# A letter table for each engine's program, and the normalisation pass on ScalarE

**Profile.** One profiled execution on the slowest core, in us unless ns is written; L12 is line 12 of the kernel. 1 busy time (PEld: TensorE's weight loads), 2 busy tenths in 40 slices (PEclk: granted clock), 3 DMA queues, 4 the chain that ended last, 5 costly groups with the idle time before them and its releaser, 6 DMA issues.

```text
span 557.5 us, 13278 instructions; the slowest of 8 cores (547.1 to 557.5 us)
## 1 busy us (share of the span) xinstructions
PE 453.5 (81%) x4598; PEld 421.0 (76%) x4598; DVE 443.3 (80%) x1323; ACT 385.5 (69%) x888; POOL 194.5 (35%) x247
## 2 busy tenths in 40 slices
PE   3839979799699979979888778788779877988857
PEld 3739868699588878978878677677679766877847
DVE  2768998969889978988878999998885989678322
ACT  2337787588567668678667778787777877876513
POOL 2352412433444344425435323232344224411410
PEclk9966587889989979989989988998899989998959
DMA  6586761320230220220210413140411303000000
GB/s 179 152 150 177 154 141 42 88 66 6 54 96 20 68 67 2 59 76 1 69 47 2 106 30 96 30 110 16 108 27 52 96 12 95 15 21 1 1 20 19
DMA packets 56001, 35.88 MB, mean 64 GB/s; under 512 B 6016, under 2 KB 52096, under 8 KB 55936
## 3 DMA queue, kind: packets, MB, share of 16 engines
q1 hardware_dynamic: 51760, 27.44, 19.2%
q10 hardware_dynamic: 4176, 7.60, 5.5%
HBM read 13.53 MB, written 1.05 MB: 26 GB/s over the span
## 4 chain that ended last, share of the span: by engine, by line
PE 48%; DVE 25%; ACT 10%; issue 9%; DMA 4%; POOL 3%; SPq 1%; DVEq 0%; ACTq 0%; PEldq 0%; POOLq 0%
PE PT L935 9%; PE T L893 9%; PE T L895 8%; PE T L894 8%; DVE PL L711 5%; PE SC L924 4%; DVE xhat L738 4%; PE T L975 3%; PE AV L951 3%; DVE PR L691 3%; DVE bn L722 2%; ACT PR L569 2%; ACT hf L613 2%; DVE nmax L685 2%; PE T L873 2%
## 5 line engine op out<-in xcount | busy, mean ns | idle before, releaser
L556 ACT ACTIVATE PH<-PT 128x512 f16<-128x512 f32 (+1 forms) x208 | 117.0, 563 | 49.5 <-PE PT L935 48.5
L711 DVE TENSOR_TENSOR PL<-PT,PH 128x512 f16<-128x512 f32 (+1 forms) x208 | 133.8, 643 | 14.6 <-ACT PH L556 14.5
L935 PE MATMUL PT<-ident,PR 128*128 128x128 f32 x768 | 131.0, 294 | 14.0 <-DVE PL L711 10.8
L569 ACT ACTIVATE PR<-PR,nmax 128x256 f32<-128x256 f32 (+1 forms) x288 | 123.2, 479 | 5.2 <-DVE nmax L691 4.4
L935 PEld LDWEIGHTS PT<-ident,PR 128*128 128x128 f32 x768 | 97.1, 153 | 23.9 <-issue 19.2
L924 PE MATMUL SC<-KS,QS 96*128 96x256 bf16 (+1 forms) x416 | 82.6, 283 | 14.1 <-DMA KS<-parts 8.9
L893 PE MATMUL T<-XH,WH 128*128 128x256 f32 x232 | 76.8, 331 | 2.5 <-DVE XL L744 1.7
L951 PE MATMUL AV<-V,PH 128*128 128x49 bf16 x768 | 71.0, 190 | 7.8 <-DVE osum L704 7.7
L691 DVE CUSTOM_DVE_ANT_0 PR<-SC,mask_add 128x256 f32<-128x256 f32 x160 | 60.7, 416 | 13.7 <-PE SC L924 13.5
L894 PE MATMUL T<-XL,WH 128*128 128x256 f32 x232 | 70.4, 303 | 0.0
L895 PE MATMUL T<-XH,WL 128*128 128x256 f32 x232 | 70.0, 302 | 0.0
(11 more groups left out here) (131 smaller groups left out, 1105.9 us busy)
## 6 DMA issues: line engine op xcount, KB each, us to landing
QS<-parts SPq DMA_DIRECT2D x156, 64.0 KB, 2.8
KS<-parts SPq DMA_DIRECT2D x156, 64.0 KB, 2.7
X<-weights ACTq DMA_DIRECT2D x17, 256.0 KB, 4.6
ctx_tok<-ctx_in SPq DMA_DIRECT2D x9, 256.0 KB, 3.1
spare<-weights ACTq DMA_DIRECT2D x6, 256.0 KB, 5.1
hf<-weights ACTq DMA_DIRECT2D x6, 256.0 KB, 3.6
X<-x SPq DMA_DIRECT2D x5, 256.0 KB, 4.7
mask_add<-mask SPq DMA_DIRECT2D x5, 256.0 KB, 2.8
```

The costliest lines, as they stand in the source:

```text
L556: act.activation(PH[j % RING_T][:, blocks(a), :], PT[j % 2][:, blocks(a), :], ACT.Copy).then_inc(sem("p_high"), 1)
L569: ins = act.activation(probs, scored, ACT.Exp, bias=nmax[:, j % RING_P, qt:qt + 1], scale=-1.0)
L711: dve.tensor_tensor(PL[j % RING_T][:, at, :], PT[j % 2][:, at, :], PH[j % RING_T][:, at, :], ALU.subtract).then_inc(sem("p_low"), 1)
L935: ins = pe.transpose(PT[j % 2][:, block_of(kc, qt), :], PR[:, j % RING_P, qt, kc * P:(kc + 1) * P], ident[:, :])
```

**Timings so far.**

- median of 3 runs: 558.24 us (557.0 to 559.37)
- profiled execution: 559.26 us, span of its slowest core 557.5 us
- spans of the eight cores: 547.1 to 557.5 us
- TensorE matmul busy: 453.5 us (81%)
- VectorE busy: 443.3 us (80%)
- ScalarE busy: 385.5 us (69%)
- GpSimd busy: 194.5 us (35%)
- chain that ended last, by engine: PE 48%, DVE 25%, ACT 10%, issue 9%, DMA 4%

**Task.**

```python
# layer 0
h = x + self_attn(layer_norm(x, g1, be1), mask)           # key mask
h = h + memory @ Wg.T + bg
y = h + relu(layer_norm(h, g2, be2) @ W1.T + b1) @ W2.T + b2
# layer 1
z = y + block_sparse_self_attn(layer_norm(y, n1_g, n1_b)) # causal; blocks kept by the router
z = z + cross_attn(layer_norm(z, n2_g, n2_b), memory)
out = z + relu(layer_norm(z, n3_g, n3_b) @ ff_w1.T + ff_b1) @ ff_w2.T + ff_b2

def layer_norm(x, g, b):
    m = mean(x); v = mean((x - m) ** 2)
    return (x - m) * rsqrt(v + 1e-5) * g + b
```

**Patch.** Each engine gets a table of letters, one letter per step. A letter names a line of work (on TensorE s for scores, t for turns, a for products, u for weight units, b for build pieces, f for the pieces behind an attention), and `in_order` takes the next step of that line. The order inside a line is the schedule's as before; how the lines are merged is now the engine's own table. On ScalarE the hidden layer's two steps, and on VectorE, ScalarE and GpSimd statistics, normalisation and transposes, are lines of their own. The pass that makes `xhat` goes from VectorE to ScalarE, as x * rstd + shift with shift = -mean * rstd; GpSimd makes the shift with two more operations. Some waits are added where the common order had kept things apart (a start product's bank, the context's halves, row 0, the o_tok buffer). The schedule's slots still give the order inside each line; the context's transposes, the gate and the router have offsets of their own in it.

```diff
+ORDER = {
+    "tensor": (
+        "uuuubbbuubububbubussbsbstsutbststabatusbatatbusustaasatsuatstaustassaatstsuttasastuaastttsaasasatbts"
...
+    "scalar": (
+        "wuuwwuntuwuwbuwuuwwwbubwuwuwnuwtwuueubwhweehehehbehweuuuhwhwbuuwuwewweheuhehuwheehuewuhheueewhuehhuh"
...
+    "vector": (
+        "unuutubuuuububunuutmmuumbmlmlmmlublluuullummbuusmmlmluslmulmlmuumlmlsmlmululmlusunmmllmsmlmtttmllbml"
...
+    "gpsimd": (
+        "nbrbknkbbboboornorkobnnborrfbffoofkobnonbnfbrffookfbonbonrforbffofobnnbrobffofforobnrbnofboffrfobonr"
...
-def unit_slot(n):
-
-    return FIRST_UNITS[n] if n < len(FIRST_UNITS) else UNIT_START + int((n - len(FIRST_UNITS)) * UNIT_SLOTS)
-
-
-TENSOR_ORDER = ["scores", "pieces", "turn", "products"]
...
+ACTS = {"tensor": ("tr", "trc", "tro", "q", "qk", "v", "outg", "out", "up", "down", "rkeys", "rhidden", "rscores"),
+        "scalar": ("norm", "tr", "trc", "tro", "qk", "v", "up", "rhidden"),
+        "vector": ("stats", "tr", "trc", "tro", "qk", "v", "out", "down3", "rsums", "rmeans", "rmask"),
+        "gpsimd": ("mask", "stats", "row", "qk", "v", "up")}
+IN_HALVES = ("v", "outg", "out", "up0", "up1", "up2", "up3", "down0", "down1", "down2", "down3")
...
+def line_of(engine, name, stage):
+
+    if engine != "tensor":
+        for start, letter in (("tr", "t"), ("stats", "n"), ("norm", "n"), ("row", "r"), ("mask", "k")):
+            if name.startswith(start):
+                return letter
+    return "b" if stage in ("build0", "build1", "build2", "route") else "f"
...
             if n:
                 eng.wait_ge(sem(f"bank{bank}_freed"), n)
+            elif bank < 2:
+                eng.wait_ge(sem("start_read"), len(START_PRODUCTS))
...
-        def stream(first_steps, last_steps, piece):
-
-            for slot in range(FIRST_SLOT, LAST_SLOT + 1):
-                for step, lag in first_steps:
-                    if 0 <= slot - lag < HEADS:
-                        step(slot - lag)
-                for name, stage_name, b in pieces_at(slot):
-                    piece(name, stage_name, b)
-                for step, lag in last_steps:
-                    if 0 <= slot - lag < HEADS:
-                        step(slot - lag)
+        def in_order(engine, lines):
+
+            done = dict.fromkeys(lines, 0)
+            for letter in ORDER[engine]:
+                step, each = lines[letter]
+                step(*each[done[letter]])
+                done[letter] += 1
+
+        heads = [(j,) for j in range(HEADS)]
+        groups = [(GROUP * n + GROUP - 1,) for n in range(HEADS // GROUP)]
+        units = [(u, n) for n, u in enumerate(UNITS)]
...
                     pool.tensor_scalar_add(veps[i % 2][:, :], mv[i % 2][:, :, 1], EPS).then_inc(sem("veps_made"), 1)
+                    pool.tensor_scalar_mul(less_mean[i % 2][:, :], mv[i % 2][:, :, 0], -1.0)
                     pool.wait_ge(sem("veps_made"), i)
                     pool.tensor_tensor(rstd[i % 2][:, :], veps[i % 2][:, :], mhalf[:, :], ALU.pow).then_inc(sem("rstd_made"), 1)
+                    pool.wait_ge(sem("rstd_made"), i)
+                    pool.tensor_tensor(shift[i % 2][:, :], less_mean[i % 2][:, :], rstd[i % 2][:, :],
+                                       ALU.mult).then_inc(sem("shift_made"), 1)
...
             def piece(name, k, b):
-                if name == "unit":
-                    if b + AHEAD < len(UNITS):
-                        load_unit(b + AHEAD)
-                    split_high(k, b)
+                if name.startswith("norm"):
+                    i = count(STATS, (f"stats{name[4]}", k, b))
+                    act.wait_ge(sem("shift_made"), i)
+
+                    place = NORMS.index((name, k, b))
+                    if place:
+                        old, old_k, old_b = NORMS[place - 1]
+                        act.wait_ge(*product(f"tr{old[4]}", old_k, old_b))
+                    for t in range(TT):
+                        ins = act.activation(xhat[:, t, :], X[b][:, t, :], ACT.Identity, bias=shift[i % 2][:, t:t + 1],
+                                             scale=rstd[i % 2][:, t:t + 1])
+                    ins.then_inc(sem("xhat_made"), 1)
                 elif name.startswith("tr"):
 
                     act.wait_ge(*product(name, k, b))
+                    place = count(CONTEXTS, (name, k, b)) - 1 if name == "trc" else 0
+                    if place:
+                        _, old_k, old_b = CONTEXTS[place - 1]
...
+            def hidden_sum(name, k, b):
+                n = HIDDEN.index((name, k, b))
+                act.wait_ge(*product(name, k, b))
+
+                if not n:
+                    act.wait_ge(sem("w_low"), last_staged(3))
+                if n:
+                    act.wait_ge(sem("h_low"), n - (is_last(k, b) and name != "up0"))
+                if is_last(k, b) and name == "up1":
+                    act.wait_ge(*product("tro", k, b))
+                h = hidden(name, k, b)
+                for j in range(KC):
+                    at = BCOL[f"up{FFN_OF[k]}_{name[2]}"] + j
+                    ins = act.activation(h[:, j, :], bank(name, k, b)[:, j, :], ACT.Relu, bias=bcol[:, at:at + 1])
+                ins.then_inc(freed(name, k, b)[0], 1)
+
+            def hidden_high(name, k, b):
+                n = HIDDEN.index((name, k, b))
+
+                if n >= 2:
+                    act.wait_ge(sem("down_part"), n - 1)
+                act.wait_ge(*freed(name, k, b))
+                act.activation(hh[n % 2][:, :, :], hidden(name, k, b)[:, :, :], ACT.Copy).then_inc(sem("h_high"), 1)
+
             for n in range(AHEAD):
                 load_unit(n)
-            stream([(high, SPLIT_LAG), (exps, EXP_LAG)], [], piece)
+            in_order("scalar", {"h": (high, heads), "e": (exps, heads), "w": (load_unit, [(n,) for n in range(AHEAD, len(UNITS))]),
+                                "u": (split_high, units), "b": (piece, pieces_of("scalar", "b")),
+                                "t": (piece, pieces_of("scalar", "t")), "n": (piece, pieces_of("scalar", "n")), "f": (hidden_sum, HIDDEN), "g": (hidden_high, HIDDEN)})
...
+                if name.startswith("stats"):
                     i = count(STATS, (name, k, b))
                     xn = X[b]
                     x_ready(dve, int(name[5]), b)
+                    if i > 2:
+                        dve.wait_ge(sem("xhat_made"), i - 2)
...
                     ins.then_inc(sem("moments_made"), 1)
-                elif name.startswith("norm"):
-                    i = count(STATS, (f"stats{name[4]}", k, b))
-                    xn = X[b]
-                    dve.wait_ge(sem("rstd_made"), i)
-
-                    place = NORMS.index((name, k, b))
-                    if place:
-                        old, old_k, old_b = NORMS[place - 1]
-                        dve.wait_ge(*product(f"tr{old[4]}", old_k, old_b))
-                    for t in range(TT):
-                        ins = dve.tensor_scalar(xhat[:, t, :], xn[:, t, :], mv[i % 2][:, t, 0:1], rstd[i % 2][:, t:t + 1],
-                                                ALU.subtract, ALU.mult)
...
+            in_order("vector", {"s": (sums, groups), "m": (minimum, heads), "l": (low_half, heads), "u": (split_low, units)}
+                     | {x: (piece, pieces_of("vector", x)) for x in "btnf"})
...
             pe.wait_ge(sem("ones_set"), 2)
-            steps = dict(scores=(scores, 0), turn=(turn, TURN_LAG), products=(products, AV_LAG))
-            for slot in range(FIRST_SLOT, LAST_SLOT + 1):
-                for what in TENSOR_ORDER:
-                    if what == "pieces":
-                        for name, stage_name, b in pieces_at(slot):
-                            for half in range(2):
-                                piece(name, stage_name, b, half)
-                    elif 0 <= slot - steps[what][1] < HEADS:
-                        steps[what][0](slot - steps[what][1])
+            def halves(letter):
+                return [(*x, half) for x in pieces_of("tensor", letter) for half in range(1 + (x[0] in IN_HALVES))]
+
+            in_order("tensor", {"s": (scores, heads), "t": (turn, heads), "a": (products, heads),
+                                "u": (start_product, [x for x in units if x[0] in SP_OF]),
+                                "b": (piece, halves("b")), "f": (piece, halves("f"))})
...
```

More of the change, by code:

```diff
@@ L78 @@
 ROW_NORM = {"ffn0": 0, "mid": 2, "ffn1": 3}
-OFFSETS = dict(build=-2, norm=1, tr=2, q0=4, qk0=4, v=6, q1=8, qk1=9, mask=10, trc=7, tro=6, out=8, stats1=8,
-               norm1=9, tr1=10, up0=12, up1=13, down0=14, up2=15, down1=16, up3=17, down2=19, down3=21)
+OFFSETS = {'build': -2,
+ 'norm': 1,
+ 'tr': 2,
+ 'q0': 4,
+ 'qk0': 4,
+ 'v': 6,
+ 'q1': 8,
+ 'qk1': 9,
+ 'mask': 10,
+ 'trc': 7,
+ 'tro': 6,
+ 'outg': 8,
+ 'out': 8,
+ 'stats1': 8,
+ 'norm1': 9,
+ 'tr1': 10,
+ 'up0': 12,
+ 'up1': 13,
+ 'down0': 14,
+ 'up2': 15,
+ 'down1': 16,
+ 'up3': 17,
+ 'down2': 19,
+ 'down3': 21,
+ 'trc2': 1,
+ 'router': 3}
@@ new lines @@
```

(160 more changed lines are left out.)

16 lines of the change are left out of this document (4 added, 12 removed).

**Predicted.** TensorE and VectorE were taken to bound the kernel's middle together, neither saturated, so the order in which engines meet decides the loss. 558 - 21 (half the xhat wait) + 4 (GpSimd chain, ScalarE queue) = 541 us, range 523 to 560.

**Outcome.** Change in run time: -6.3%.

The kernel after takes 522.86 us (median of 4 runs, 522.5 to 524.36) against 558.32 us for the kernel before in the same runs: a ratio of 0.9371, with a 95% interval of 0.9344 to 0.9398. The profiled execution's slowest core has a span of 520.7 us, against 557.5 us before.

The account below looks back on a forecast made before the run.

Parts of the forecast that it names:

- the largest single wait, 41.7 us: TensorE's transposes of the normalised tokens wait for VectorE's xhat: 41.7 us in 21 waits, about 2 us each.
- The reason that it gave for this wait: At the pass: rstd is ready long before VectorE, busy with heads, reaches it, while TensorE stands at the transpose.
- the places of their own: Letter tables let ScalarE's pass and TensorE's transpose stand at their own places instead of common slots; no separate size given.
- half of that wait as saved (21 us): At TensorE's transposes of the normalised tokens: half of the 41.7 us wait for xhat taken as saved, 21 us.
- The 4 us: Charge for the longer GpSimd chain and ScalarE's queue: an estimated 0.2 us at each of 21 waits.
- TensorE's arithmetic is unchanged: On TensorE: arithmetic stays the same, and waits for banks, heads and stacking remain; no term in the sum.
- the scale is ready long before VectorE, busy with heads, reaches the pass: At VectorE's normalisation pass: VectorE waits only 2.6 us for rstd, so it was taken to come late.
- VectorE's 29.4 us come back only where it leads: The pass leaving VectorE (46 of 679 ns, 29.4 us) pays only where VectorE leads, as from 320 to 400 us.
- Both prices of the new work: ScalarE's 46 passes at 473 ns, about 22 us added; GpSimd's two extra operations per statistic, at most 1.5 us latency.
- The rival, fixed places that don't fit the chip: Tables' places misfit the chip's durations: nothing of 21 us saved, 10 us new waits, 568 us; slower had chance 0.18.
- its first half: In the rival: TensorE stands at heads and banks; the other half has ScalarE's pass queued behind exponentials.

**Why the prediction was right about the way and wrong about the size.**

- **The main cause.** The letter tables put the pass and the transposes of the normalised tokens behind the statistic by as much work as the chain of statistic, scale and pass takes, without making the heads late. TensorE's idle time ahead of those transposes, between the first and the last product with V, fell from 37.8 to 2.5 us, and the rest of its idle time hardly moved (34.0 to 36.9 us). With the tables and the pass still on VectorE the kernel took 532.4 us: 25 of the 35 us are the tables'. With the tables of the kernel after, and only those transposes three places earlier on TensorE, it took 552.4 us, 29.5 us more; the idle time directly ahead of them rose from 2.5 to 25.3 us, and that ahead of all other steps fell from 36.9 to 32.6.

- **Right: which wait would go.** The forecast took the largest single wait, 41.7 us in which TensorE stood for the normalised tokens, as what the change acts on. It fell to 11.7 us, in 4 waits in place of 21. The reason that it gave for this wait, VectorE late with the pass, was wrong, and the pass's move alone did not help. That the time fell all the same is owed to the places of their own, which it named as well; so far the right way was luck.

- **Wrong: half of that wait as saved (21 us).** This is the term that was mis-sized; the half was a guess. Between the first and the last product with V 35.3 of 37.8 us went. The 4 us were charged for a longer GpSimd chain and a queue on ScalarE. What came were 2.9 us more idle time ahead of TensorE's other steps, so that the sizes are close is luck. Left out of the sum, since TensorE's arithmetic is unchanged, was its busy time in that stretch, 6.3 us less at a granted clock of 0.96 in place of 0.93, and a start 3.2 us longer. So 35.3 - 2.9 + 6.3 = 38.7 us in the middle; with 3.2 us lost ahead of it and 1.3 us gained behind it, 36.8 us between the two profiled spans.

- **Wrong: "the scale is ready long before VectorE, busy with heads, reaches the pass".** I read that from VectorE's short wait for rstd, 2.6 us. In the kernel before, 14 of the 23 passes begin within 0.1 us of the end of GpSimd's rstd. VectorE's other work just filled the time of the chain, so neither waited long for the other; TensorE alone came too early, since the grid gives it few steps between an output projection and the transposes (six, all of heads, for most of the hidden layers; 9 to 15 in the tables, the last sequence aside). With the pass moved to ScalarE at the same slot, and nothing else changed, the kernel took 560.7 us, 0.6% more than before, and TensorE still waited 42.6 us.

- **Put at nothing: the pass's move off VectorE.** The forecast said that VectorE's 29.4 us come back only where it leads, and gave them no term. Inside the tables the move to ScalarE is worth 9.5 us (532.4 to 522.9 us); in the grid it costs 3 us, with ScalarE standing 32.7 us at a shift that was not made yet. Both prices of the new work were off as well: ScalarE's pass took 599 ns, where the forecast took 473 from an activation out of PSUM, and GpSimd's two new operations took 0.43 us together, where it allowed 1.5.

- **The rival, fixed places that don't fit the chip.** It forecast 568 us for the tables and did not happen there, but its first half, TensorE standing at heads, is what the grid did when its places were moved. With the transposes one slot later the kernel took 556.8 us, with the pass on ScalarE too 574.0 us, and with the pass on ScalarE, one slot later, and the transposes two slots later 557.0 us. Each time the idle time ahead of the transposes of the tokens fell to 6.6 to 11.8 us, and that ahead of the heads' transposes rose from 14.0 us to between 30.6 and 36.5 us.

- **What stays open.** Why the tables can move the transposes without making the heads late was not separated. In their timeline TensorE does projections of a coming attention behind the statistic; and their heads run with lags that vary, where the grid has one slot for all. Either may be the reason, but of the 9 to 15 steps no more than three are of a build, and the one hidden layer with 15 has none. The number of steps alone is not it: in the grid with the pass on ScalarE and the transposes two slots later they had twelve ahead of them, and the kernel took 557.0 us. That three places undo most of the gain also tells how finely this order is fitted to the chip's times, and no run moved another step by three places. So part of those 29.5 us may be what any displaced step would cost; 10.6 us of them are TensorE's busy time and not idle time.

**What to carry to other kernels.**

When an in-order engine stands at one step again and again, lay the timelines of all the engines on its chain side by side before deciding which is late: a releaser that hardly waits itself may still be exactly on time, and the waiter too early. Moving the step to a freer engine, or to a later slot of the common grid, only renamed the wait here; what paid was an order for each engine by itself, with other work in the gap, and the test is whether the sum of idle time falls, not the wait that was aimed at.

**What the runs showed of the hardware.**

VectorE's pass, SBUF to SBUF, took 400 ns at the least, 408 in the median and up to 1371 ns, while ScalarE's pass on the same data took 583 to 661 ns in all 46. The long ones lie beside GpSimd's operations: all 16 passes over 0.5 us overlap one, and 27 of the other 30 overlap none. The timeline of the kernel before shows a pair of passes that takes 2.60 us, and two operations of GpSimd on SBUF the first of which begins 0.12 us ahead of it while the second ends 0.15 us before it does:

```profile
254.03 1.29 POOL L486 TENSOR_TENSOR X<-X,R 128x512 f32<-128x512 f32 x1
254.15 2.60 DVE L738 TENSOR_SCALAR xhat<-X,mv,rstd 128x256 f32<-128x256 f32 x2
255.29 1.31 POOL L508 TENSOR_TENSOR hl<-hf,hh 128x512 fp32r<-128x512 f32 x1
```

Each of the two passes grew to the length of one GpSimd operation. The Trainium skill, page "SBUF — State Buffer", section "Who interferes with whom", says that VectorE and GpSimd share a pair of SBUF ports, that a tensor_scalar can enter the mode that takes it, and that the one that comes second is blocked for the other's whole instruction, while ScalarE waits on nobody. The trace agrees in both halves: up to 1371 against 400 ns on VectorE, and on ScalarE 584 to 661 ns for the 30 passes that overlap an operation of GpSimd, 583 to 609 ns for the other 16. Over the 46 passes of the kernel before it comes to some 12 us: their lengths add up to 31.2 us (46 of 679 ns), where 46 times the median would be 18.8.

TensorE's busy time for the same matmuls was not the same in these kernels, and its idle time does not tell how long it is. Between the first and the last product with V it was 394.0 us at a granted clock of 0.96 with 39 us of idle time (the kernel after), 400.3 at 0.93 with 72 (the kernel before), 404.5 at 0.94 with 58 (the transposes three places earlier), 410.7 at 0.91 with 75 (the grid with the pass on ScalarE and the transposes one slot later) and 397.9 at 0.94 with 75 (the same with the transposes two slots later and the pass one). The kernel that idled least was granted the most, but the two grids idle alike and lie 13 us apart. So the 6.3 us that the change saves there are measured, and what sets them stays open.
